# Edge-list setup of a graph kernel: order of the degree and frame products, operands moved to PSUM, and another way to add equal keys

**Profile.** One profiled execution on the slowest core, in us unless ns is written; L12 is line 12 of the kernel. 1 busy time (PEld: TensorE's weight loads), 2 busy tenths in 40 slices (PEclk: granted clock), 3 DMA queues, 4 the chain that ended last, 5 costly groups with the idle time before them and its releaser, 6 DMA issues.

```text
span 9585.0 us, 146347 instructions
## 1 busy us (share of the span) xinstructions
PE 8085.1 (84%) x50733; PEld 4300.4 (45%) x50733; DVE 4452.8 (46%) x12492; ACT 5554.3 (58%) x7291; POOL 6938.5 (72%) x7453
## 2 busy tenths in 40 slices
PE   4755676999999999999999999999999766666666
PEld 3743673433333333333333333333333466656565
DVE  7655673333333333333333333333333555566666
ACT  2410344788787877888878788888888411111111
POOL 7754657777777777777777777777777577777776
PEclk5567556999999999999999999999999676677776
DMA  9933245999999999999999999999999555555554
GB/s 359 371 125 37 51 107 183 336 357 340 343 340 345 343 343 342 339 348 341 346 346 335 344 341 345 346 338 345 337 344 338 173 146 145 146 145 145 145 144 122
DMA packets 1524154, 2579.37 MB, mean 269 GB/s; under 512 B 837002, under 2 KB 872365, under 8 KB 1523408
## 3 DMA queue, kind: packets, MB, share of 16 engines
q1 hardware_dynamic: 976912, 2208.84, 64.4%
q0 software_dynamic: 231328, 257.72, 10.0%
q10 hardware_dynamic: 315168, 103.36, 4.8%
HBM read 2336.76 MB, written 232.35 MB: 268 GB/s over the span
## 4 chain that ended last, share of the span: by engine, by line
POOL 50%; PE 20%; issue 17%; DVE 6%; DMA 4%; ACT 2%; ACTq 1%; DVEq 0%; SPq 0%; POOLq 0%
POOL arena L1851 34%; POOL arena L1867 15%; PE banks L2775 13%; PE banks L2729 3%; DVE arena L2239 3%; ACT arena L1907 2%; DMA arena<-node_rows,src_idx 2%; PE banks L2837 1%; ACTq L1884 1%; DMA u_sb<-key_rows 1%; PE banks L2742 1%; DVE arena L2350 1%; POOL dense L1820 1%; DVE arena L2352 1%; DVE x_sb L2276 1%
## 5 line engine op out<-in xcount | busy, mean ns | idle before, releaser
L1931 ACT ACTIVATE arena<-arena 128x1024 f32<-128x1024 f32 x4900 | 4761.6, 1044 | 1187.3 <-DMA arena<-dense 1140.7
L1851 POOL DMA_INDIRECT arena<-node_rows,src_idx x4528 | 4273.4, 944 | 1401.7 <-issue 1371.0
L2775 PE MATMUL banks<-arena,u_sb 128*64 128x512 f32 x11760 | 2606.9, 594 | 86.4 <-ACT arena L1931 86.3
L2775 PE MATMUL banks<-arena 128*64 128x512 f32 x12000 | 2662.3, 594 | 0.1
L1867 POOL DMA_INDIRECT arena<-kv_rows,src_idx x1563 | 1482.1, 948 | 544.9 <-issue 476.1
L2775 PEld LDWEIGHTS banks<-arena,u_sb 128*64 128x64 f32 x11760 | 859.0, 137 | 1514.0 <-issue 1440.0
L2775 PEld LDWEIGHTS banks<-arena 128*64 128x64 f32 x12000 | 884.1, 137 | 1450.3 <-issue 1370.7
L1820 POOL DMA_INDIRECT dense<-arena x948 | 967.9, 1021 | 576.4 <-issue 286.7
L2476 DVE TENSOR_SCALAR arena<-banks,step_rel,w_tab 128x64 f32<-128x64 f32 x4538 | 1213.6, 336 | 116.0 <-DVE arena L2487 86.7
L2729 PE MATMUL banks<-arena 128*128 128x98 f32 x3136 | 717.0, 421 | 497.4 <-ACT arena L1907 497.3
L2548 DVE MEMSET arena<- 128x128 f32 x510 | 83.9, 165 | 2013.9 <-PE banks L2830 2008.7
(11 more groups left out here) (321 smaller groups left out, 5290.9 us busy)
## 6 DMA issues: line engine op xcount, KB each, us to landing
arena<-dense SPq DMA_DIRECT2D x3490, 512.0 KB
dense<-blank SPq DMA_DIRECT2D x8, 13056.0 KB, 88.7
arena<-in_dst_dram SPq DMA_DIRECT2D x195, 512.0 KB
arena<-node_rows,src_idx POOLq DMA_INDIRECT x4528
arena<-in_edge_attr_dram SPq DMA_DIRECT2D x195, 256.0 KB
dense<-blank SPq DMA_DIRECT2D x1, 45200.0 KB, 169.8
u_sb<-key_rows ACTq DMA_DIRECT2D x144, 200.0 KB
arena<-q_rows SPq DMA_DIRECT2D x784, 32.0 KB
```

Source lines behind the costliest of these rows:

```text
L1851: gp.indirect_dma_start(out=rows_in[:, n % ROWS, s, :], out_offset=None, in_=rows, in_offset=bass.IndirectOffsetOnAxis(ap=idx.bitcast(U32) ...
L1931: nc.scalar.activation(planes[:, q % PLANES, half, :], ring[:, n % SLOTS, :], ACT.Relu, scale=-1.0 if half else 1.0).then_inc(planes_act, 1)
L2775: done = mm(banks[h * D:(h + 1) * D, sum_slot(k, g), :], u, rows[:, h * 512:(h + 1) * 512], start=first, stop=last, tile_position=(0, h * ...
```

**Starting point.**

| | before |
|---|---|
| median time of 3 runs | 9593.19 us (9590.88 to 9603.14) |
| profiled execution, its own time | 9586.81 us |
| span of the profile | 9585.0 us |
| PE busy, whole span | 8085.1 us (84%) |
| POOL busy, whole span | 6938.5 us (72%) |
| ACT busy, whole span | 5554.3 us (58%) |
| DVE busy, whole span | 4452.8 us (46%) |
| DVE busy, 300 to 450 us | 97.34 us of 150 |
| DVE busy, 1200 to 1350 us | 110.08 us of 150 |
| indirect writes to `dense` (POOL, L1820) | 948, mean 1021 ns, 576.4 us idle before them |

**Computes.**

```python
def _L0_gnn_ref(feat, edge_weight, src, dst):
    loop = jnp.arange(n, dtype=src.dtype)
    s = jnp.concatenate([src, loop])
    d = jnp.concatenate([dst, loop])
    w = jnp.concatenate([edge_weight, jnp.ones((n,), feat.dtype)])
    deg_out = jax.ops.segment_sum(w, s, num_segments=n)
    deg_in = jax.ops.segment_sum(w, d, num_segments=n)
    ...
    wn = w * inv_sqrt_out[s] * inv_sqrt_in[d]
    def step(h, _):
        agg = jax.ops.segment_sum(h[s] * wn[:, None], d, num_segments=n)
        return ((1.0 - ALPHA) * agg + ALPHA * feat_0, None)
    h, _ = jax.lax.scan(step, feat, None, length=10)
    return h
x = _layernorm(x + _L0_gnn_ref(x, edge_weight, src, dst), axis=-1)
x = _layernorm(x + _L1_gnn_ref(x, edge_attr_64, edge_index, ...), axis=-1)
```

**Change tried.** Five things change, all in the setup.

- TensorE multiplies the frames of a batch before it waits for ScalarE's scaled rows and multiplies the degree products, where it did so after them.
- The keys that VectorE compares with are first copied to PSUM, and the frames' masks are made in PSUM.
- In the sum rounds each edge is also compared with the 128 edges before it. An edge with an equal key before it is sent to a spare row, and the first one sums over the 129 edges from itself on. GpSimd no longer waits for earlier writes to land. A load serves two rounds and not three, and is eight DMAs with windows of each partition's own, where it was two DMAs with rows broadcast to all partitions.
- The index lists of the tiles 146 to 1050 are built in eight pieces after the rounds 3 to 10, where they were built at once after round 10.
- The spare rows' numbers of two lists share one list.

```diff
+INDEX_FROM = 3
+INDEX_PARTS = 8
 FETCH_AT = 12
 HOT_FROM = 15
-LOAD_ROUNDS = (3, 3)
+SUM_LOAD = 2
+SUM_REACH = 128
 FOLD_LOAD = 5
...
-    ROUNDS_OF_LOAD = [LOAD_ROUNDS[near] if c < SUM_CHUNKS else FOLD_LOAD for c, (n, near) in enumerate(CHUNKS)]
+    ROUNDS_OF_LOAD = [SUM_LOAD if c < SUM_CHUNKS else FOLD_LOAD for c in range(len(CHUNKS))]
...
-        ADDS_READY += [ready + 1] * m if c >= SUM_CHUNKS else [ready + 1 + z for z in range(m)]
+        ADDS_READY += [ready + 1] * m
...
-                if r and not folded:
-                    for s in range(STREAMS):
-                        pool.wait_ge(added[s], 16 * r)
...
             for s, t in enumerate(round_tiles(r)):
-                if i and not folded:
-                    pool.wait_ge(added[s], 16 * r)
-                idx = add_idx if folded else dense_idx
-                gp.indirect_dma_start(out=dense, out_offset=bass.IndirectOffsetOnAxis(ap=idx[:, t:t + 1].bitcast(U32), axis=0),
+                gp.indirect_dma_start(out=dense, out_offset=bass.IndirectOffsetOnAxis(ap=add_idx[:, t:t + 1].bitcast(U32), axis=0),
                                      in_=add_w[:, t:t + 1], in_offset=None).then_inc(added[s], 16)
...
-            at = (CHUNK_AT[c] + i - near) * P
-            for a, of in enumerate((key_rows, edge_weight)):
-                rows = of[at:at + size * STREAMS * P].rearrange("(s e) -> s e", s=STREAMS)[:, 0:(m + 2 * near) * P]
-                act.dma_start(row_in[n % 2][a][:, :, 0:(m + 2 * near) * P], rows.partition_broadcast(P)).then_inc(rows_loaded[n % 2], 16)
+            for s in range(STREAMS):
+                at = (CHUNK_AT[c] + s * size + i) * P
+                act.dma_start(sum_keys[n % 2][:, s * m:(s + 1) * m, :], bass.AP(key_rows.tensor, key_rows.offset + at - SUM_REACH, [[1, P], [P, m], [1, 2 * SUM_REACH + 1]])).then_inc(rows_loaded[n % 2], 16)
+                act.dma_start(sum_w[n % 2][:, s * m:(s + 1) * m, :], bass.AP(edge_weight.tensor, edge_weight.offset + at, [[1, P], [P, m], [1, SUM_REACH + 1]])).then_inc(rows_loaded[n % 2], 16)
...
         iota_ps = banks[:, 7, 0:P]
+        key_ps = banks[:, 7, P:P + STREAMS * FOLD_LOAD]
+        mask_ps = banks[:, 7, 256:256 + 2 * FRAME * FRAME_COLS].rearrange("p (a s d) -> p a s d", a=2, s=FRAME)
...
-            same, mask = col_same[:, f % 2], col_mask[:, f % 2]
+            same, mask = col_same[:, f % 2], mask_ps[:, f % 2]
             cut(v.tensor_tensor(same, iota_ps[:, 0:FRAME_COLS].unsqueeze(1).broadcast_to([P, FRAME, FRAME_COLS]), low_rel[:, of_frame].unsqueeze(2).broadcast_to([P, FRAME, FRAME_COLS]), ALU.is_equal))
             cut(v.tensor_tensor(mask, same, low_w[:, of_frame].unsqueeze(2).broadcast_to([P, FRAME, FRAME_COLS]), ALU.mult))
...
+            folded = c >= SUM_CHUNKS
+            if at == 0:
+                m = LOADS[load][2]
+                n, reach = STREAMS * m, REACH if folded else SUM_REACH
+                same, rows = (fold_same, fold_in[load % 2]) if folded else (sum_same, sum_keys[load % 2])
+
...
+                before = of_load(same_before, SUM_TILES) if folded else in_load(fold_else_f)
+                fold(v.tensor_copy(in_load(key_ps), of_load(key, 0)))
+                fold(v.tensor_tensor(by_key(same), by_key(rows), in_load(key_ps).unsqueeze(3).broadcast_to([P, STREAMS, m, reach]), ALU.is_equal))
+                if folded:
+                    dve.sem_inc(rows_done, m)
+                fold(v.tensor_reduce(before, by_key(same), AX, ALU.max))
+                fold(v.tensor_scalar(in_load(fold_keep), before, 0.0, -1.0, ALU.is_gt, ALU.add))
+                fold(v.scalar_tensor_tensor(in_load(fold_else), before, 0.0, of_load(trash, FIRST_TILE), ALU.is_gt, ALU.mult))
+                fold(v.tensor_tensor(of_load(add_idx, 0), of_load(dense_idx, 0), in_load(fold_keep), ALU.bitwise_and))
+                fold(v.tensor_tensor(of_load(add_idx, 0), of_load(add_idx, 0), in_load(fold_else), ALU.bitwise_or))
+                if not folded:
...
+                    for z in range(n):
+                        t = CHUNK_AT[c] + z // m * size + i + z % m
+                        last = v.scalar_tensor_tensor(sum_junk[:, z, :], rows[:, z, SUM_REACH:], key[:, t:t + 1], sum_w[load % 2][:, z, :], ALU.is_equal, ALU.mult, accum_out=add_w[:, t:t + 1])
+                    fold(last)
+                    dve.sem_inc(rows_done, m)
                 dve.sem_inc(adds_ready, 1)
...
-            if rnd == CHUNKS[-1][0] + CHUNKS[-2][0] - 1:
-                index_tiles(FIRST_TILE, CHUNK_AT[-2])
+            if INDEX_FROM <= rnd < INDEX_FROM + INDEX_PARTS:
+                cut_at = [FIRST_TILE + (CHUNK_AT[-2] - FIRST_TILE) * z // INDEX_PARTS for z in range(INDEX_PARTS + 1)]
+                z = INDEX_PARTS - 1 - (rnd - INDEX_FROM)
+                index_tiles(cut_at[z], cut_at[z + 1])
...
             end = n == HOT_BATCHES - 1
-            pe.wait_ge(hots_scaled, n + 1)
-            for t in range(HB):
-                mm(banks[:, 4, 0:NB], hot_lo[:, n % 2, t, :], hot_hw[:, n % 2, t, 0:NB], start=False, stop=end and t == HB - 1, skip_group_check=True)
             if n in COL_BATCHES:
                 for t in range(HB):
                     k = hot_tile(n, t)
@@ -2741,6 +2746,9 @@
                     for d0, d1, part in frame_parts(f, lo, hi):
                         last = mm(part, hot_lo[:, n % 2, t, :], col_hot[:, k % 2, d0 - lo:d1 - lo, :].rearrange("p d h -> p (d h)"), start=False, stop=k % FRAME == FRAME - 1, skip_group_check=True)
                     last.then_inc(cols_used, 1)
+            pe.wait_ge(hots_scaled, n + 1)
+            for t in range(HB):
+                mm(banks[:, 4, 0:NB], hot_lo[:, n % 2, t, :], hot_hw[:, n % 2, t, 0:NB], start=False, stop=end and t == HB - 1, skip_group_check=True)
             for t in range(HB):
                 s0 = BASE[hot_tile(n, t) // 2] // QUART
                 at = t % 4 * QUART
```

More of the change, by code:

```diff
@@ L1245, in fast @@
     tmp_i = carve(TILES, dt=I32)
-    ROW = max(n + 2 * near for near, n in enumerate(LOAD_ROUNDS)) * P
-    assert 3 * STREAMS * ROW <= carve.at and 3 * QB * GE <= (NB - 1) * D
+    SUM_ROW = STREAMS * SUM_LOAD * (3 * SUM_REACH + 2)
+    assert 2 * SUM_ROW <= carve.at and 3 * QB * GE <= (NB - 1) * D
     src_lo = carve(TILES)
@@ L1262, in fast @@
     low_bad = carve(2 * PIECES + 1)
-    col_mask = carve(2, FRAME, FRAME_COLS)
     col_same = carve(2, FRAME, FRAME_COLS)
     col_hot = carve(2, WIDEST, NB)
-    low_trash = carve(COL_TILES - FIRST_TILE)
     low_keep = carve(COL_TILES - FIRST_TILE, dt=I32)
     low_else = carve(COL_TILES - FIRST_TILE, dt=I32)
-    compared = carve(max(STREAMS * 3 * P, STREAMS * FOLD_LOAD * REACH))
-    junk = compared[:, 0:STREAMS * 3 * P].rearrange("p (s e) -> p s e", s=STREAMS)
+    compared = carve(STREAMS * FOLD_LOAD * REACH)
+    assert STREAMS * SUM_LOAD * (SUM_REACH + 1) <= STREAMS * FOLD_LOAD * REACH
+    sum_same = compared[:, 0:STREAMS * SUM_LOAD * SUM_REACH].rearrange("p (t e) -> p t e", e=SUM_REACH)
+    sum_junk = compared[:, 0:STREAMS * SUM_LOAD * (SUM_REACH + 1)].rearrange("p (t e) -> p t e", e=SUM_REACH + 1)
     fold_same = compared[:, 0:STREAMS * FOLD_LOAD * REACH].rearrange("p (t e) -> p t e", e=REACH)
@@ L1283, in fast @@
     same_before = carve(FOLD_TILES)
-    trash = carve(FOLD_TILES)
+    fold_else_f = carve(STREAMS * SUM_LOAD)
+    trash = carve(DENSE_TILES - FIRST_TILE)
+    low_trash = trash[:, 0:COL_TILES - FIRST_TILE]
+    rest = carve(1)
     nth_tile = carve(FOLD_TILES)
@@ L1303, in fast @@
     FOLD_ROW = STREAMS * FOLD_LOAD * REACH
-    HOTS_AT = STREAMS * ROW + FOLD_ROW
+    HOTS_AT = 2 * FOLD_ROW
     spill_hot = [u_sb[:, at:at + 8 * P].rearrange("p (i e) -> p i e", e=P) for at in range(HOTS_AT, HOTS_AT + SPILL * 8 * P, 8 * P)]
[L1306 to L1309, removed]
+    assert HOTS_AT + SPILL * 8 * P <= NB * D
+    fold_in = [u_sb[:, at:at + FOLD_ROW].rearrange("p (t e) -> p t e", e=REACH) for at in (0, FOLD_ROW)]
+    sum_keys = [arena[:, at:at + STREAMS * SUM_LOAD * (2 * SUM_REACH + 1)].rearrange("p (t e) -> p t e", e=2 * SUM_REACH + 1) for at in (0, SUM_ROW)]
+    sum_w = [arena[:, at - STREAMS * SUM_LOAD * (SUM_REACH + 1):at].rearrange("p (t e) -> p t e", e=SUM_REACH + 1) for at in (SUM_ROW, 2 * SUM_ROW)]
     RING_ROW = RING + FRAME_COLS
@@ L1631, in fast @@
     LOADS = [(CHUNK_ORDER[0], sum(FIRST_LOADS[:z]), m) for z, m in enumerate(FIRST_LOADS)]
-    ROUNDS_OF_LOAD = [LOAD_ROUNDS[near] if c < SUM_CHUNKS else FOLD_LOAD for c, (n, near) in enumerate(CHUNKS)]
+    ROUNDS_OF_LOAD = [SUM_LOAD if c < SUM_CHUNKS else FOLD_LOAD for c in range(len(CHUNKS))]
     LOADS += [(c, i, min(ROUNDS_OF_LOAD[c], CHUNKS[c][0] - i)) for c in CHUNK_ORDER[1:] for i in range(0, CHUNKS[c][0], ROUNDS_OF_LOAD[c])]
-    assert sum(FIRST_LOADS) == CHUNKS[CHUNK_ORDER[0]][0]
+    assert sum(FIRST_LOADS) == CHUNKS[CHUNK_ORDER[0]][0] and INDEX_FROM + INDEX_PARTS == CHUNKS[-1][0] + CHUNKS[-2][0]
```

(23 more changed lines are left out.)

**Forecast.** Until late in the setup the chain of one-hot batches (VectorE, ScalarE, TensorE and back) sets the pace; GpSimd's writes follow, and the flag awaits their landing. Sum: -96 - 35 + 30 + 14 = -87 us, so 9506 us, range 9450 to 9555.

**Outcome.** Change in run time: -0.91%.

The changed kernel takes 9506.34 us (median of 4 runs, 9502.51 to 9508.99), the kernel before, beside it, 9592.03 us: a ratio of 0.9909, 95% interval 0.9892 to 0.9926, or 85.7 us less. The forecast was 9506 us.

What follows compares the result with a forecast made beforehand.

Steps and rivals of the forecast that it cites:

- The frames' first wait: Frames of the setup: most of VectorE's 6.55 us wait in each of twenty batches goes, net 4.8 us each, 96 us.
- What comes back: Frames: some of the saved wait returns, because the degree products now delay the next batch's frames; 4.8 of 6.55 us remain.
- GpSimd trails less: Setup's end: without GpSimd's waits for landings in the sum rounds, the 60 us it trails VectorE shrink by some 35 us.
- The sum rounds cost VectorE more: Sum rounds: about 5.8 us a load against 3.7, or 38 us over 18 loads, 30 of them counted on the chain.
- Copies and pieces: Setup: key copies cost some 9 us, index pieces 5 us; mask and compared keys in PSUM nothing to a few microseconds.
- The way to slower: DMA issues delay 18 loads some 7 us each, stores set the frames: about 9630 us; slower by over 0.2%: chance 0.05.

**Why the prediction was right.**

The forecast of 9506 us was met, and the main cause is the one it named: TensorE multiplies the frames of a batch ahead of the degree products. Put alone into the kernel before, this reordering took it from 9586.98 to 9475.14 us; with it alone taken out of the changed kernel, the time was 9608.92 us. All of the gain is the order's, and the other parts cost some 22 to 24 us of it: without the order they made the kernel 21.9 us slower than before (13 to 32 us by the interval), and the order alone gained 111.8 us where the whole change, run again on another chip, gained 87.5.

- **The frames' first wait.** The forecast was that VectorE's wait of 6.55 us for the first frame product of each of twenty batches would mostly go, for 96 us. Measured: from the first to the last add of a frame 345.3 us instead of 450.0, so 104.7 us. The product had stood behind a wait for ScalarE's scaled rows, which it doesn't use, and behind the degree products. The mechanism was right and the size 9 us too small. The largest single wait of the kernel before, 21.6 us, is one thing that the term left out: there ScalarE stood at a store of finished columns and then at the issue of four loads (18 us from 901 to 918.6 us) before it came to scale the batch, and the frame products waited with it, though they need nothing of it. ScalarE is held like this in the changed kernel too, where one load issue took 14.5 us, but no frame product waits for it. With the order undone in the changed kernel a wait of 20.6 us is there again; in the changed kernel none is above 1.14 us.
- **What comes back.** The forecast let about 1.75 us of the wait return in each batch, 35 us in all, because the degree products would delay the next batch's frames. That step doesn't hold: in all twenty batches TensorE stood idle, 0.8 to 8.4 us, before the first frame product, for want of VectorE's operand. What is left of the waits for frame products is short, 37 us in waits of at most 1.14 us, where the kernel before had 14 us beside its twenty long ones. The rest of what was lost is elsewhere: VectorE waits 15.7 us and not 9.2 for stores of finished columns.
- **GpSimd trails less.** The forecast took 35 us off the 60.68 us that the flag waited for GpSimd's writes. The stretch from the copy of the degree sums to the flag fell by 45.9 us, from 75.4 to 29.5, and it can't fall further this way: what it ends with is VectorE's own chain and the store behind it. GpSimd's last round is issued at 1456.85 us, before VectorE's copy at 1464.23, and it then waits 21.3 us for VectorE.
- **The sum rounds cost VectorE more.** The forecast counted 30 us on the chain, and the stretch from the first sum to the copy of the degree sums grew by 47.6 us (191.4 to 239.0). This term was mis-sized most. The extra work in it was 36.6 us, close to the 38 forecast (the forecast's own rows give 5.7 us a load against 3.8, or 34 us), but all of it came through, since VectorE was already busy 85% of that stretch (163.35 of 191.35 us); taking 8 us off for overlap was wrong. The other 10.9 us are idle time that the forecast had not counted: 4.4 us of waits for the results of VectorE's own sums, 1.9 of gaps between small instructions, 0.8 for a load and 3.7 for TensorE. About 8 us more stand ahead of the stretch: with the sum rounds of before in the changed kernel, the time from the last frame add to the first sum was 292.7 us and not 300.6, some 4 us of it the first load's compare and reduction.
- **Copies and pieces.** 14 us were forecast, 9 for the key copies and 5 for the index lists in pieces. The stretches ahead of the sum rounds outside the frames grew by 5.9 and 10.5 us, of which 8 belong to the sum rounds as just said, so that 8.5 are left. The pieces alone cost VectorE 21 us of work, but most of it fell where VectorE waits for key loads anyway. With keys and masks in SBUF again the changed kernel took 9487.53 us, with the index lists built at once 9486.16 us, where the whole change took 9495.73.
- **The way to slower.** The forecast feared that eight DMA issues for every two rounds would hold up ScalarE and make the loads late, and that stores would set the frames. ScalarE was held 39.7 us in the sum rounds, but VectorE waited for their loads 4.6 us in all where it had waited 3.8, and in the frames 6.5 us longer for stores. The price of 9630 us was also short of its own terms: 18 loads at 7 us bring 9506 to 9632 without any loss of the frames' gain.
- **The balance.** -104.7 - 45.9 + 55.5 + 8.5 = -86.6 us against -96 - 35 + 30 + 14 = -87, with the 8 us counted to the sum rounds. The terms were off by 9, 11, 25.5 and 5.5 us, and the error of the sum rounds cancelled the other three. The forecast was right in cause and in sign of every term, and lucky in its sum.

The sum rounds' rebuilding, the longest part of the change, brought nothing: with the rounds of before in its place the kernel took 9482.92 us. It moved the end from GpSimd, which no longer waits for landings, to VectorE, which now does two more passes over 1,024 elements for every eight tiles. 46 us went from the one, and 48 to 56 us came onto the other.

The operands in PSUM point the same way: they cut GpSimd's mean from 1,028 to 975 ns an instruction, some 50 us in 948, on an engine that doesn't set the end, and they cost VectorE 65 small copies, on the engine that does. That GpSimd and VectorE contend when a VectorE instruction has both inputs in SBUF is a statement of the Trainium skill ("GPSIMD Engine Reference", section 8, Key points: "Shares its SBUF interfaces with VectorE"). This case's traces agree: of the indirect writes that met a compare of 1,600 elements with both inputs in SBUF, about half took more than 1.5 us (21 of 41 in the changed kernel with keys and masks in SBUF again, one of them 2.49 us), and with the keys in PSUM none of 46 took more than 0.96. VectorE's compare itself didn't change, 1,823 and 1,821 ns for 1,600 elements.

What stays open: the small parts' prices one by one. Taken out singly, the sum rounds, the PSUM operands and the index pieces gave 17, 12 and 10 us by the medians, 38 together, where all of them cost 22 to 24; the intervals are too wide to say whether that is overlap or scatter. Whether anything would be gained if another engine issued the loads of the sum rounds wasn't tried. VectorE waits 18.3 us for TensorE in that stretch, and how much of it is the issues' isn't shown. Why one load issue behind a store takes 14 us isn't shown.

**What to carry to other kernels.**

On an engine that works in the order of the program, put the work that others wait for ahead of work that itself waits: a wait for an operand that the next product doesn't need holds up that product and every reader of it. When two engines end a stage nearly together, shortening one by giving the other work only changes the name of the one that ends last; look for the busy share of the engine that takes the work (85% here) before counting any of it as hidden. And when a change has several parts, run the strongest alone: here it was worth 112 us, and the whole 87.

**What the runs showed of the hardware that wasn't expected.**

The TensorE clock granted in the frames rose with the order. The mean was 0.75 of full speed before (600 to 800 us, TensorE busy 114.7 us of 200) and 0.81 after (142.0 us busy), between the two levels of 1.2 and 2.4 GHz; with the order alone it was 0.83, and with the order alone undone 0.75. Sixteen degree products that took 3.73 us behind a pause of 9.86 us took 1.92 us right behind frame products. Over all 3,136 degree products the busy time fell from 717.0 to 689.1 us. Outside the frames it was lower: its mean was 0.53 in both kernels, from 120 to 600 us and from 1000 to 1350 us.

A load issue on ScalarE right behind a store of finished columns took 14.61 us in the kernel before and 14.2 to 14.7 in all the others, and behind the last such store 9.7 to 10.5, where the median of these issues was 0.55 us.
